# A decoder layer of state-space mixer, attention and routed FFN: column-tiled y products, plain fp32 for some weight units, a reordered first stage and a third bank for the last output

## The diff under test

Units 0 to 3 and the last gate unit of each group (12 of 109) are no longer split: TensorE multiplies the raw fp32 weights by an unsplit copy of h, `h_all`, in one plain fp32 matmul per k tile. The other units keep the three products, and the rings of the split weights count only them. Each y product is issued as two matmuls, one for the output rows 0 to 63 and one for 64 to 111, with the matching columns of the decay matrix as weights. In the first stage the norm weights are loaded ahead of unit 0, the waits for the constants are parted, both factors of the two norms are applied in one pass, seven matmuls run ahead of the first transpose, and unit 10 no longer waits for the running sums. The stream has an SBUF buffer of its own and no way through DRAM. The last group's output is made in three banks of 384, 384 and 256 columns, the logits are made 48 columns wide with zero padding, and some small buffers share the storage of `gate` and `y`.

```diff
+COL = 64
...
-U_AFTER_SUMS = 10
+WARM_START = 7
+WARM_Z = 3
+WHOLE_FIRST = 4
+LOGIT_COLS = 48
+LAST_PARTS = [(0, 384), (384, 768), (768, 1024)]
...
+def whole_units():
+
+    return set(range(WHOLE_FIRST)) | {unit_of(g, FIRST_OUT - 1) for g in range(G)}
...
-        base = pre_both[:]
+        base = sb("base", [S, D])[:]
...
             sp.dma_start(early, x_d).then_inc(x_in, 16)
-            sp.dma_start(const[:], const32).then_inc(const_in, 16)
+            sp.dma_start(const[:], const32).then_inc(ident_in, 16)
+            sp.dma_start(norm_w[:], nw_d).then_inc(norm_in, 16)
             for u in range(N_MIX):
                 if u == 1:
-                    for dst, src in ((norm_w[:], nw_d), (rows[:], rows_d)):
-                        sp.dma_start(dst, src).then_inc(const_in, 16)
+                    sp.dma_start(rows[:], rows_d).then_inc(rows_in, 16)
                 if u == 2:
                     for dst, src in ((par[:], par_d), (gnw[:], gn_d)):
                         sp.dma_start(dst, src).then_inc(par_in, 16)
-                if u == U_AFTER_SUMS:
-
-                    sp.wait_ge(cs_out, 32)
                 if u >= RAW:
 
-                    sp.wait_ge(lo_done, u - RAW + 1)
+                    free_raw(sp, u - RAW)
                 n = KD * P if u == 0 else UNIT
                 sp.dma_start(raw_slot(u)[:, 0:n], w_d[u, :, 0:n]).then_inc(w_in[u % RAW], 16)
...
+            pool.wait_ge(ln_step, 4)
+            nc.gpsimd.tensor_tensor(small[:, 4:5], small[:, 3:4], small[:, 20:21], ALU.pow).then_inc(pow_done, 1)
+            nc.gpsimd.tensor_scalar(small[:, 5:6], small[:, 1:2], EPS, None, ALU.add).then_inc(eps_added, 1)
+            pool.wait_ge(eps_added, 1)
+            nc.gpsimd.tensor_tensor(small[:, 2:3], small[:, 5:6], small[:, 20:21], ALU.pow).then_inc(pow_done, 1)
 
             pool.wait_ge(ln_added, 1)
-            pool.dma_start(base_dram, early).then_inc(base_out, 16)
...
-            pool.wait_ge(pre_turned, 3 * G)
-            pool.wait_ge(base_out, 16)
-            pool.dma_start(base, base_dram).then_inc(base_in, 16)
...
             def project(u, c, width, k_tiles):
 
-                pe.wait_ge(lo_done, u + 1)
                 first, last = k_tiles[0] == 0, k_tiles[-1] == KD - 1
+                if u in whole:
+                    pe.wait_ge(w_in[u % RAW], 16 * (u // RAW + 1))
+                    for j, k in enumerate(k_tiles):
+                        mm = pe.matmul(proj[c % 2][0:S, 0:width], h_all[:, k, :], raw_slot(u)[:, j * width:(j + 1) * width],
+                                       start=(first and j == 0), stop=(last and j == len(k_tiles) - 1))
+                    mm.then_inc(unit_done, 1)
+                    return
+                if u == split_units[0]:
+                    pe.wait_ge(h_lo_done, 2)
+                pe.wait_ge(lo_done, splits(u))
                 split_products(proj[c % 2][0:S, 0:width], u, lambda j: slice(j * width, (j + 1) * width),
                                (h_hi, h_lo), k_tiles, first, last).then_inc(unit_done, 1)
 
             def project_dt():
 
-                pe.wait_ge(h_lo_done, 2)
+                pe.wait_ge(h_copied, 2)
                 project(0, 0, P, range(KD))
...
+                    pe.wait_ge(exp_done, BLOCKS * G)
                 kt = [2 * j, 2 * j + 1]
                 last = last_group and j == N_OUT - 1
-                order = [(n, h) for h in range(2) for n in range(2)] if last else [(n, h) for n in range(2) for h in range(2)]
-                for n, h in order:
-                        k = kt[n]
-                        for m, (l, w) in enumerate([(y_hi, w_hi), (y_lo, w_hi), (y_hi, w_lo)]):
-                            mm = pe.matmul(dst[h][0:S, :], l[:, k, :], w[u % len(w)][:, n * D + h * HALF:n * D + (h + 1) * HALF],
-                                           start=(g in (0, G - 1) and k == 0 and m == 0),
-                                           stop=(g >= G - 2 and k == KG - 1 and m == 2))
-                        if last and n == 1:
-                            mm.then_inc(x1_out, 1)
+                dst = list(zip(last_banks, LAST_PARTS)) if last_group else list(zip(acc, [(0, HALF), (HALF, D)]))
+                order = [(n, d) for d in dst for n in range(2)] if last else [(n, d) for n in range(2) for d in dst]
+                for n, (bank, (lo, hi)) in order:
+                    k = kt[n]
+                    for m, (l, w) in enumerate([(y_hi, hi_of), (y_lo, hi_of), (y_hi, lo_of)]):
+                        mm = pe.matmul(bank[0:S, 0:hi - lo], l[:, k, :], w(u)[:, n * D + lo:n * D + hi],
+                                       start=(g in (0, G - 1) and k == 0 and m == 0),
+                                       stop=(g >= G - 2 and k == KG - 1 and m == 2))
+                    if last and n == 1:
+                        mm.then_inc(x1_out, 1)
                 if not last:
...
-                    mm = pe.matmul(y_ps[0:S, n * HP:(n + 1) * HP], decay[:, head, :], hid[:, head * HP:(head + 1) * HP],
-                                   start=True, stop=True)
+                    for lo, hi in ((0, COL), (COL, S)):
+                        mm = pe.matmul(y_ps[lo:hi, n * HP:(n + 1) * HP], decay[:, head, lo:hi],
+                                       hid[:, head * HP:(head + 1) * HP], start=True, stop=True)
...
+            pe.wait_ge(ident_in, 16)
+            for _ in range(WARM_START):
+                pe.matmul(seg_ps[:, 0:P], ident, ident, start=True, stop=True)
             turn_h(0)
             turn_h(1)
             project_dt()
             slot(0, 0)
+            slot(0, 1)
             turn_pre(0, 0)
-            slot(0, 1)
             cumulate()
             slot(0, 2)
             slot(0, 3)
...
+            keep_warm(proj[1], WARM_Z)
             pe.wait_ge(z_copied, 2)
             pe.wait_ge(segc_in, 48)
+            pe.wait_ge(pad_set, 1)
             for k in range(KD):
-                mm = pe.matmul(proj[0][0:S, 0:NE], stream_t[:, k, :], gate_w[:, k, :], start=(k == 0), stop=(k == KD - 1))
+                mm = pe.matmul(proj[0][0:S, 0:LOGIT_COLS], stream_t[:, k, :], gate_w[:, k * NE:k * NE + LOGIT_COLS],
+                               start=(k == 0), stop=(k == KD - 1))
...
-                nc.scalar.activation(junk[:], half(y, h), ACT.Square, accum_out=small[:, n:n + 1]).then_inc(sq_done, 1)
+                nc.scalar.activation(half(gate, h), half(y, h), ACT.Square, accum_out=small[:, n:n + 1]).then_inc(sq_done, 1)
...
-            split_hi(0)
+            act.wait_ge(h_turned, 1)
+            nc.scalar.copy(h_all[:, 0:TPH, :], turned(t_pre)).then_inc(h_copied, 1)
             h_high(0)
+            act.wait_ge(h_copied, 2)
             h_high(1)
-            split_hi(1)
-            split_hi(2)
             softplus_log()
-            split_hi(3)
+            evict(0, 0)
+            log_dt()
+            tap0(0, 0)
             split_hi(4)
-            evict(0, 0)
             split_hi(5)
-            tap0(0, 0)
-            log_dt()
             silu(0, 0)
...
             def add_out(h):
 
-                v.wait_ge(base_in, 16)
+                v.wait_ge(ln_added, 1)
...
-                stt(half(base, h), proj[h][0:S, :], small[:, 14:15], half(base, h), ALU.mult, ALU.add).then_inc(x1_done, 1)
+                lo, hi = LAST_PARTS[h]
+                stt(base[:, lo:hi], last_banks[h][0:S, 0:hi - lo], small[:, 14:15], base[:, lo:hi], ALU.mult, ALU.add)\
+                    .then_inc(x1_done, 1)
...
             input_norm()
-            split_lo(0)
+            v.wait_ge(h_turned, 2)
+            v.wait_ge(h_copied, 1)
+            nc.vector.tensor_copy(h_all[:, TPH:KD, :], turned(t_mix)).then_inc(h_copied, 1)
             h_low(0)
             h_low(1)
             bias_dt()
-            split_lo(1)
+            softplus_dt()
             stream_in()
-            softplus_dt()
-            split_lo(2)
-            split_lo(3)
+            taps(0, 0)
             slot(0, 0)
-            taps(0, 0)
+            split_sums()
             slot(0, 1)
-            split_sums()
             slot(0, 2)
```

More of the change, by code:

```diff
@@ L76, in build @@
     is_out = out_units()
+    whole = whole_units()
+    split_units = [u for u in range(N_MIX) if u not in whole]
+    place = {u: n for n, u in enumerate(split_units)}
+    place.update({N_MIX + n: len(split_units) + n for n in range(N_FFN)})
     with ExitStack() as ctx:
@@ L127, in build @@
         small = sb("small", [S, 40])
[L128 to L132, removed]
+        cs_f = y_rows[:, 0:2 * S].rearrange("p (n i) -> p n i", n=2)
+        dt_tok = gate[:, 0:HEADS]
+        cs_p = y_rows[:, 4 * S:4 * S + 3 * S // 2].bitcast(BF16).rearrange("p (c i) -> p c i", c=3)
+        cs_n = y_rows[:, 2 * S:2 * S + 3 * S // 2].bitcast(BF16).rearrange("p (c i) -> p c i", c=3)
         cs_pos = nc.dram_tensor("cs_pos", (HEADS, 3, S), BF16).ap()
@@ L180, in ctx_part, with hi_of, lo_of, splits @@
             lo, hi = CTX_PARTS[n]
```

(76 more changed lines are left out.)

96 lines of the change are left out of this document (42 added, 54 removed).

## The program it belongs to

```python
def _L0_attn_ref(x, norm_w, in_proj_w, conv_w, conv_b, dt_bias, A_log, Dp, gnorm_w, out_proj_w):
    H_M, P_M, G_M, N_M, K_CONV, CHUNK = (128, 64, 8, 128, 4, 128)
    ...
    h = x * jax.lax.rsqrt(jnp.mean(x * x, axis=-1, keepdims=True) + EPS) * norm_w
    proj = jnp.einsum('bsd,od->bso', h, in_proj_w)
    gate = proj[..., :D_INNER]
    hBC = proj[..., D_INNER:D_INNER + CONV_DIM]
    dt = proj[..., D_INNER + CONV_DIM:]
    hBC = jax.nn.silu(causal_conv(hBC, conv_w, conv_b))
    ...
    dt = jax.nn.softplus(dt + dt_bias)
    ...
    L = jnp.exp(segsum(Ac))
    M = jnp.einsum('bcihn,bcjhn->bcijh', Ch, Bh) * jnp.transpose(L, (0, 2, 3, 4, 1))
    Y_diag = jnp.einsum('bcijh,bcjhp->bcihp', M, hc)
    ...
    y = (Y_diag + Y_off).reshape(b, S, H_M, P_M)[:, :s] + D_res
    ...
    yg = y * jax.nn.silu(gate)
    ygr = yg.reshape(b, s, G_M, gsz)
    ygr = ygr * jax.lax.rsqrt(jnp.mean(ygr * ygr, axis=-1, keepdims=True) + EPS)
    y = ygr.reshape(b, s, D_INNER) * gnorm_w
    out = jnp.einsum('bsd,od->bso', y, out_proj_w)
    return residual + out

def _L0_xattn_ref(query, key):
    a = jnp.einsum('bqd,bkd->bqk', query, key)
    return jnp.einsum('bqk,bkd->bqd', jax.nn.softmax(a, axis=-1), key)

def _L0_ffn_ref(x, weight, bias, gate_w, in_channel_scale, out_channel_scale):
    ...
    routing = jax.nn.softmax(xf @ gate_w.T, axis=1)
    out = xf * (routing @ in_channel_scale) @ sign(weight).T * (routing @ out_channel_scale) + bias

x = x + _L0_attn_ref(_layernorm(x), ...)            # x: (8, 112, 1024) fp32
x = x + _L0_xattn_ref(_layernorm(x), ctx_4096)      # ctx: (8, 375, 1024)
x = x + _L0_ffn_ref(_layernorm(x), ...)
```

## The kernel as it stood

| | |
|---|---|
| median of the runs (range) | 451.28 us (449.58 to 480.99) |
| the profiled execution: time, span of its slowest core | 450.25 us, 448.4 us |
| busy over the span: TensorE, VectorE, ScalarE, GpSimd | 402.7, 379.0, 348.0, 63.7 us |
| the stretch from 189 to 235 us: TensorE, VectorE, ScalarE busy | 45.03, 44.38, 41.98 of 46 us, granted clock 1.00, 308 GB/s |
| the stretch from 50 to 97 us | 41.30, 40.34, 37.65 of 47 us, granted clock 0.91, DMA share 1.00, 330 GB/s |
| the stretch from 375 to 400 us | 20.50, 18.91, 13.98 of 25 us, granted clock 0.80 |
| bytes moved | 121.54 MB, mean 271 GB/s |

### Profiler output for the unedited kernel

How to read it: one execution, slowest core, us unless ns; L and a number is a source line. 1 busy time by engine, 2 the same in 40 slices (tenths; PEclk the granted TensorE clock), 3 DMA queues, 4 the chain that set the end, 5 groups by cost and what they waited for, 6 DMA issues and landing times.

```text
span 448.4 us, 6005 instructions; the slowest of 8 cores (443.7 to 448.4 us)
## 1 busy us (share of the span) xinstructions
PE 402.7 (90%) x2071; PEld 316.2 (71%) x2071; DVE 379.0 (85%) x538; ACT 348.0 (78%) x439; POOL 63.7 (14%) x77
## 2 busy tenths in 40 slices
PE   0589786999999999999999999999999999498896
PEld 0577565777877787778777877887787777376765
DVE  2497887999999999999999989999999999483532
ACT  1486577999799979997999799979999998536020
POOL 2020100400040004001400130013002304011100
PEclk9999896999999999999999999999999999889958
DMA  8999699999999999889987997799789973871001
GB/s 171 329 345 284 193 324 349 335 348 348 349 338 323 297 318 337 299 281 321 333 289 287 336 342 269 292 327 330 304 276 305 336 278 77 213 269 51 0 0 42
DMA packets 18384, 121.54 MB, mean 271 GB/s; under 512 B 2573, under 2 KB 3294, under 8 KB 4277
## 3 DMA queue, kind: packets, MB, share of 16 engines
q1 hardware_dynamic: 17202, 118.83, 79.3%
q0 software_dynamic: 1152, 2.33, 1.9%
HBM read 120.05 MB, written 1.09 MB: 270 GB/s over the span
## 4 chain that ended last, share of the span: by engine, by line
PE 43%; DVE 17%; issue 17%; DMA 13%; POOL 5%; ACT 3%; SPq 2%; DVEq 0%; POOLq 0%; ACTq 0%
PE acc L409 15%; PE proj L376 14%; DMA raw<-in_w 10%; DVE w_lo L997 5%; DVE conv L1103 4%; POOL skip L335 3%; DMA pre<-base_dram 3%; PE y_ps L497 2%; DVE y L1131 2%; PE proj L409 2%; PE acc L683 2%; PE seg_ps L484 1%; PE t_mix L473 1%; DVE decay L1117 1%; SPq L255 1%
## 5 line engine op out<-in xcount | busy, mean ns | idle before, releaser
L1002 DVE TENSOR_TENSOR w_lo<-raw,w_hi 128x2048 fp32r<-128x2048 f32 (+1 forms) x73 | 163.7, 2278 | 5.9 <-ACT w_hi L716 5.9
L716 ACT CAST w_hi<-raw 128x2048 fp32r<-128x2048 f32 (+1 forms) x73 | 136.9, 1907 | 19.9 <-DMA raw<-in_w 19.9
L376 PE MATMUL proj<-w_hi,h_hi 128*112 128x512 f32 (+2 forms) x328 | 129.2, 394 | 5.8 <-DVE w_lo L1002 3.1
L376 PE MATMUL proj<-w_lo,h_hi 128*112 128x512 f32 (+2 forms) x328 | 124.4, 379 | 0.0
L376 PE MATMUL proj<-w_hi,h_lo 128*112 128x512 f32 (+2 forms) x328 | 123.5, 377 | 0.0
L997 DVE SCALAR_TENSOR_TENSOR w_lo<-raw,gnw,w_hi 128x1024 fp32r<-128x1024 f32 x64 | 79.2, 1286 | 0.5 <-ACT w_hi L709 0.5
L376 PEld LDWEIGHTS proj<-w_hi,h_hi 128*112 128x112 f32 x328 | 59.9, 183 | 19.9 <-DVE w_lo L1002 3.5
L376 PEld LDWEIGHTS proj<-w_lo,h_hi 128*112 128x112 f32 x328 | 59.7, 182 | 14.7
L376 PEld LDWEIGHTS proj<-w_hi,h_lo 128*112 128x112 f32 x328 | 60.2, 184 | 13.9
L709 ACT ACTIVATE w_hi<-raw,gnw 128x1024 fp32r<-128x1024 f32 x64 | 69.8, 1148 | 0.0
L1103 DVE SCALAR_TENSOR_TENSOR conv<-t_pre,par,conv 128x111 f32<-128x111 f32 (+2 forms) x240 | 59.5, 319 | 1.1 <-ACT conv L750 1.1
(11 more groups left out here) (179 smaller groups left out, 448.0 us busy)
## 6 DMA issues: line engine op xcount, KB each, us to landing
raw<-in_w SPq DMA_DIRECT2D x108, 1024.0 KB, 10.4
raw<-in_ctx_t SPq DMA_DIRECT2D x1, 1504.0 KB, 6.6
raw<-in_ctx_n SPq DMA_DIRECT2D x1, 1500.0 KB
raw<-in_w SPq DMA_DIRECT2D x1, 512.0 KB, 8.7
decay<-in_x SPq DMA_DIRECT2D x1, 448.0 KB, 3.3
hid<-in_norm_w SPq DMA_DIRECT2D x1, 448.0 KB, 9.0
base_dram<-decay POOLq DMA_DIRECT2D x1, 448.0 KB, 10.1
pre<-base_dram POOLq DMA_DIRECT2D x1, 448.0 KB, 13.2
```

The source lines that it names most:

```text
L376: mm = pe.matmul(dst, l[:, k, :], w[u % len(w)][:, cols(j)], start=first and j == 0 and n == 0, stop=last and j == len(k_tiles) - 1 and n ...
L716: nc.scalar.copy(w_hi[u % RING_HI][:, 0:n], raw_slot(u)[:, 0:n]).then_inc(hi_done, 1)
L1002: tt(w_lo[u % RING_LO][:, 0:n], raw_slot(u)[:, 0:n], w_hi[u % RING_HI][:, 0:n].bitcast(F32), ALU.subtract)\
```

## Forecast, written ahead of the run

The repeated group, 44.3 us each with TensorE and VectorE both nearly full, was taken to set most of the time. 451.3 - 3 (groups) - 8 (start) - 3.5 (end) = 436.8, say 437 us; range 425 to 449.

## On the chip

New time over old: 0.973, so faster.

| | before | after |
|---|---|---|
| median of the runs (range) | 450.43 us (448.94 to 480.99) | 447.85 us (437.77 to 473.78) |
| ratio of undisturbed runs, 95% interval | | 0.973 [0.968, 0.978] |
| spans of the eight cores | 443.7 to 448.4 us, mean 445.8 | 430.4 to 435.9 us, mean 433.6 |

By the ratio the change brings 2.7%, 12.2 us, and the mean spans of the two profiled executions say the same.

A forecast was written before the change was run, and what follows sets the result against it.

The forecast's parts named there:

- the start: First stage: first matmul at about 11 us instead of 17.16, earlier transfers, weights then pacing; 8 us off in all.
- the groups: Repeated groups: with unsplit gate unit, column tiles and less waiting between engines, about 0.4 us less each, 3 over seven.
- the mixer's end: End of the mixer: stream kept in SBUF, so its 5.79 us wait for DRAM goes; 3.5 us gained.
- the last stage: Wider logits, named together with the third bank: they come to nothing, within 1 us.
- The rival: Y products: column tiles run one after another, 0.9 us more per half, 14 us; about 460 us; chance of slower 0.05.
- Its second reason: First stage: transfers no longer stop for the sums, so one that landed at 66.6 us comes earlier; no separate size.

## Review

### Why the forecast held, and which of its terms did not

The forecast was 437 us from 451.3; measured were 2.7% or 12.2 us less than before, 437.0 to 438.5 us in undisturbed runs. The direction, the range and the mechanism of the groups were right. Of its terms the start was three times too large, the groups and the mixer's end were too small, the last stage was said to be nothing, and a loss of 4.7 us ahead of the attention was not in it.

**Main cause.** No single part brings the 12.2 us; three of about 4 us each do: the clock of the last stage (3.8), the groups together with the stream in SBUF (4.3), and what is left for the reordered start and the third bank (4.1). Marks in both traces put 2.5 us before the first y product, 5.1 between the first and the last, and 4.7 from there to the mixer's end; then 4.7 are lost before the attention and 4.6 won back by the end. Runs put prices on the parts. With narrow logits and no warming matmuls, as before, the end came 3.1 us later by the cores of one undisturbed run and 3.9 by four cores of the profile. Of the 3.9, 3.2 arise behind the first attention matmul, where the granted clock falls to 0.50: this is the largest single price. Column tiles and unsplit gate units together with the stream in SBUF are worth 4.3 us (the end at 437.9 with all three undone, instead of 433.6). The other 7.9 us stand in that kernel as well, against the kernel before: 2.3 at its first y product, 4.1 by the transpose of the routing weights, and 3.8 behind it, where the logits' clock counts. The reordered first stage and the third bank were not priced by runs of their own, so the 4.1 us are theirs only by what is left over.

**The group: right in mechanism, forecast 3 us, measured 5.1.** The forecast said that TensorE (45.0 us busy of 46) and VectorE (44.4) both had to shrink, that the unsplit gate unit costs TensorE 0.7 us and frees 2.2 of VectorE, and that the column tiles pay that back with 0.3 to 0.4 us a half. Measured: 3.44 us instead of 2.76 (0.68), and 1.07 instead of 1.53 us (0.46). The Trainium skill, "FP8 and Floating Point Precision", section "TensorE Precision Notes", counts four passes through the array for true fp32. The trace comes near it: 3.44 us over four matmuls are 0.86 us for 512 columns, and an fp32r matmul of the same size takes 0.23 us (2.76 over twelve), so the factor is 3.7. What the forecast did not say is that the two edits depend on each other. Group length, us:

| | gate unit split | gate unit unsplit |
|---|---|---|
| y product in one piece | 44.34 | 44.04 |
| y product in two column tiles | 44.33 | 43.51 |

With the gate unit split, the tiles shorten the y products by 0.9 us a group and the group by nothing: VectorE is busy for 42.4 of 44 us and TensorE waits 4.7 us in four groups for it at the transposes of y. With VectorE relieved (41.1 of 44) the group falls by 0.3 us with the y product in one piece and by 0.5 more with the tiles. The Trainium skill, "TensorEngine Tiling (Array Packing)", "PSUM Bottleneck", says that tiling speeds up TensorE but not the evacuation of PSUM. Here, too, the engine that TensorE waits for got nothing from the tiles and the group stayed at 44.33 us, though it is the splitting of weights that fills most of VectorE's time (219.4 of 356.9 us), and not PSUM.

**The rival did not come.** The forecast's way to 460 us was tiles that run one after another, 0.9 us more a half. 32 records took 1.07 us where 16 took 1.53, a factor of 1.43. At the 0.86 us for 512 columns above, sixteen products of 64 columns in a row would take 1.7 us by an estimate, so the tiles did overlap. "TensorEngine Tiling (Array Packing)" of the Trainium skill, "Key Properties", says that different tiles can load weights and multiply in parallel; the 1.07 us agree.

**The start: forecast 8 us, measured 2.5. This step failed.** The first product did start 4.5 us earlier (forecast 6), but group 0 gave 2.0 of it back. From 14 to 50 us the queues moved 327 GB/s at a DMA share of 1.00 and TensorE was busy for 27.6 of 36 us, no more than before (28.9). Up to the first y product it was busy 0.8 us longer and idle 1.3 us longer than before, and its waits for split weights grew from 3.0 to 5.5 us (means over cores): an earlier TensorE waits longer for the weights. The forecast named that ("the weights pace this stage") and still counted most of the head start as won. Its second reason brought nothing: with the wait for the running sums put back the DMA queue stood there for 16 to 20 us again, and the first y product started at 71.3 us, without it at 71.7.

**The end of the mixer: forecast 3.5 us, and 4.7 came, but were covered.** The stream's 5.79 us wait for DRAM went as said. With the trip put back VectorE waited 6.7 us and the mixer ended 6.0 us later, yet the kernel only 0.9 us. The first FFN unit lands at 391.6 us, behind the mixer's end (386.7), and ScalarE takes it ahead of the attention's queries: a floor under the scores. TensorE stands, and the scores then run at a mean granted clock of 0.67 and take 9.0 us, where they took 7.8 before and 7.1 with the trip put back, at 1.00. With ScalarE's work on that unit moved behind the queries, from the mixer's end to the first score it took 4.3 us instead of 7.7, and the kernel took 432.60 us in its one undisturbed run. The same floor takes a good part of what tiles and gate units win: undone together they cost 0.7 us at the end, undone where the stream goes through DRAM as well 3.5 us (437.9 against 434.4), and undone with that work moved 3.6 to 4.3 us (436.2 to 436.9 against 432.60). Undone one at a time, with the floor in place, they cost 3.1 us (tiles) and 2.1 (gate units), more than both together; why is open. The forecast asked what the mixer's end waits for and not what waits behind it.

**The last stage: the forecast said that the wider logits (and the third bank, at the mixer's end) come to nothing, within 1 us; from the attention on 4.6 us were won, 3.2 of them by the logits and the warming matmuls. This step failed.** It was costed by the widths of a few matmuls (1.85 us before, 1.77 after for the logits, indeed nothing) and not by the clock behind them. In the kernel before, the clock was 0.50 from 425 us on, after a stretch with TensorE busy for 2.27 of 3 us and thin matmuls of 8 columns; two matmuls over the routing took 1.91 us there and 1.02 after. With the logits 8 columns wide and the three warming matmuls gone, the way from the routing weights to the first FFN matmul was 5.9 us again, not 3.4. Width and warming matmuls were not tried apart, so which of them keeps the clock up is open.

That the sum came close, 14.5 us against 12.2, is luck in good part: 5.5 too many at the start met 2.1 too few in the groups and 1.2 at the mixer's end, and two steps that it did not have, 4.7 us lost and 4.6 won, cancel each other.

### What to carry to other kernels

Where two engines are both nearly full, price edits as a pair: here the tiles were worth 0 us a group without the relief of VectorE and 0.5 with it. Before a gain at the end of a stage is counted, find the transfer that the next stage waits for and the order in which an engine takes it; a loss of 6 us at the mixer's end cost 0.9 at the kernel's, and one operation of 1.9 us moved behind the queries gave some 5 us. In a thin tail read the granted clock of each stretch before the widths of the matmuls.

### What was not expected of the hardware

- Two column tiles of 64 and 48 fp32 weight columns with 64 moving columns took 1.07 us for eight heads, one tile of 112 took 1.53, though the number of records doubled from 16 to 32.
- Widening the logits from 8 to 48 columns together with three warming matmuls left the logits' own time unchanged (1.85 and 1.77 us) and kept the clock at 1.00 over the routing, where it had been 0.50, worth 3.1 to 3.9 us at the end. Half-clock time behind the last y product fell from 23.9 us to 13.4 on average over the cores, and was 20.9 on four cores with both undone.
- ScalarE's 1.9 us on one early FFN unit, ahead of the queries, left TensorE idle for 2.7 to 3.0 us, and the scores behind it ran at a mean granted clock of 0.67 and took 9.0 us instead of 7.8.
